# Splitting each layer's last two windows into four halves, and preparing the second graph stage's comparisons one window ahead

## The edit

Five things are changed. In each layer the last two windows become four of half the length (768 edges of each half), with 12 gathers each, and without the one-hot product that replaces one gather in a full window. In the second stage VectorE makes the one-hot matrices, targets and hot columns of a window during the window before, in pieces of four tiles; the merges stand at the head of PE's window, and a window's scatters wait for one merged group of eight tiles at a time. The node rows of both halves are turned by one product in place of two. PE turns all three groups of the next window's rows ahead of the last `add_up`. The skip path's features `xin` are loaded, and their bias is added, ahead of the first layer. The lists made at the start share SBUF with the sums.

```diff
+LAST = 4
+LW = NW - LAST // 2 + LAST
+FULLW = LW - LAST
...
-            src_n = sb("src_n", [ROWS, W], F32, c)
-            wgt_n = sb("wgt_n", [ROWS, W], F32, c)
-            hi_t = sb("hi_t", [ROWS, W], F32, c)
+            src_n, wgt_n, hi_t = (t[0:ROWS, :] for t in (den[0], den[1], num[0]))
...
+                    sp.wait_ge(pads_ok, 6)
+                    load_small_lists()
                     ...
+                    sp.dma_start(xin[0:N // NT, :, :].rearrange("p t d -> p (t d)"),
+                                 x.rearrange("(p t) d -> p (t d)", t=NT)).then_inc(fx_in, 16)
...
# GpSimd, layers
+                    def window(g, i, l, b, gt=GT, small=None):
+                        if small is None:
+                            g_.wait_ge(idx_in[b], 32 * (l * FULL_PAIRS + i + 1))
+                            g_.sem_inc(gather_go, 1)
+                        for k in range(NG * gt):
+                            if k % gt == 0 and (small is None or k == 0):
+                                g_.wait_ge(z_ps, NG * g + (k // gt + 1 if small is None else NG) - NG * 2 + Z0)
                                 g_.sem_inc(gather_go, 1)
+                            for h in range(1 if k == 0 and small is None else 0, 2):
+                                g_.indirect_dma_start(xg[b][:, k if small is None else K // 2 + k, h, :], None, h_tab[:, :], ...
...
+                        for s in range(LAST):
+                            window(l * LW + FULLW + s, FULL_PAIRS + s // 2, l, s % 2, GT // 2, s)
...
# TensorE, layers
+                        for s in range(LAST):
+                            forward(g0 + FULLW + s, FULL_PAIRS + s // 2, l, s % 2, GT // 2)
+                            back(g0 + FULLW + s - 1, (s - 1) % 2, GT // 2 if s else GT)
+                        back(g0 + LW - 1, 1, GT // 2)
...
# VectorE, ahead of the layers
+                    v.memset(idx_last[:, :, :, :], 0).then_inc(pads_ok, 1)
+                    v.memset(xin[96:P, :, :], 0.0).then_inc(pads_ok, 1)
                     ...
+                    v.wait_ge(fx_in, 16)
+                    v.tensor_tensor(xin[:, :, :], xin[:, :, :], linbs.unsqueeze(1).broadcast_to([P, NT, D]), ALU.add
+                                    ).then_inc(lin_ok, 1)
...
# VectorE, layers
+                        for s in range(LAST):
+                            window(l * LW + FULLW + s, FULLW + s, FULL_PAIRS + s // 2, l, s % 2, W // 2)
...
# GpSimd, second stage
                     def scatter(w, b, first=False):
-                        g_.wait_ge(v_sb, NB * (w + 1) + V0)
-                        g_.sem_inc(scat_go, 1)
                         g_.wait_ge(tgt_ok, w + 1 + T0)
                         g_.sem_inc(scat_go, 1)
                         for t_ in range(ST):
+                            if t_ % TB == 0:
+                                g_.wait_ge(v_sb, NB * w + t_ // TB + 1 + V0)
+                                g_.sem_inc(scat_go, 1)
...
# TensorE, second stage
                         for j in range(GT):
-                            for h in range(2):
-                                ins = pe.matmul(heads_bank[h * D:(h + 1) * D, j * P:(j + 1) * P],
-                                                hd[b][:, h, g * GT + j, :], ident[:, :], start=True, stop=True)
+                            ins = pe.matmul(heads_bank[:, j * P:(j + 1) * P], hd[b][:, g * GT + j, :, :].rearrange("p h d -> p (h d)"),
+                                            ident[:, :], start=True, stop=True)
...
                     def window(w, b, nxt):
                         for n in range(XT - 1):
+                            if n < NB:
+                                merge(w, b, n)
+                            if n < NG and nxt is not None:
+                                heads_of(w + 1, nxt, 1 - b, n)
                             add_up(w, b, n)
-                            if n < 2 and nxt is not None:
-                                heads_of(w + 1, nxt, 1 - b, n + 1)
-                            if n > 0 and n <= NB:
-                                merge(w, b, n - 1)
-                        for q in range(XT - 2, NB):
-                            merge(w, b, q)
-                        if nxt is None:
-                            add_up(w, b, XT - 1)
-                            return
-                        rows_of(w + 1, 1 - b, 0)
-                        rows_of(w + 1, 1 - b, 1)
+                        if nxt is not None:
+                            for g in range(NG):
+                                rows_of(w + 1, 1 - b, g)
                         add_up(w, b, XT - 1)
-                        rows_of(w + 1, 1 - b, 2)
...
-                        heads_of(2 * i + 2, i + 1, 0, 0)
                         window(2 * i + 1, 1, i + 1)
-                        heads_of(2 * i + 3, i + 1, 1, 0)
...
# VectorE, second stage
-                    v.memset(xin[:, :, :], 0.0).then_inc(fclr, 1)
...
-                    v.wait_ge(fx_in, 16)
-                    v.tensor_tensor(xin[:, :, :], xin[:, :, :], linbs.unsqueeze(1).broadcast_to([P, NT, D]), ALU.add
-                                    ).then_inc(lin_ok, 1)
-                    v.wait_ge(lin_ok, 1)
...
                     def window(w, i, b, nxt):
-                        link = Chain(v, m_step, w * MS)
-                        hots(w, i, b, link)
+                        link = Chain(v, m_step, (w + 1) * MS)
                         for n in range(XT):
                             spread_out(w, b, n)
-                            if n < NG and nxt is not None:
+                            if nxt is None:
+                                continue
+                            if n < NG:
                                 spread(w + 1, 1 - b, n)
-                            if 0 < n <= NB:
-                                compare(w, i, b, n - 1, link)
-                        targets(w, b, link)
+                            compare(w + 1, nxt, 1 - b, n, link)
+                            if n == NG:
+                                hots(w + 1, nxt, 1 - b, link)
+                        if nxt is not None:
+                            targets(w + 1, 1 - b, link)
```

More of the change, by code:

```diff
@@ L528, in gnn, with landed_in, xg_count @@
             BU = 2 * NG
-            Z0, U0, L0, M0, S0, BP0, BS0, A0, D0, X0 = 2 * NG, NG, 2, 2, 2, 2 * BU, BU + 1, 2, 1, 1
-            PAIRS = NW // 2
+            idx_last_in = sem("idx_last_in")
+            LAST_LISTS = sum(E - h * HALF - FULLW * W - s * W // 2 > 0 for s in range(LAST) for h in range(2))
+            Z0, U0, L0, M0, S0, BP0, BS0, A0, D0, X0 = 2 * NG, NG, 2, 2, 2, 2 * BU, BU + 1, 2, 1, 2
+            PAIRS = LW // 2
+            FULL_PAIRS = FULLW // 2
+            def landed_in(gt, gr):
+                return 16 * (2 * gt - (gt == GT and gr == 0))
+            def xg_count(l, i, gt, gr):
+                big, small = landed_in(GT, gr), landed_in(GT // 2, gr)
+                before = big * i if gt == GT else big * FULL_PAIRS + small * (i - FULL_PAIRS)
+                return l * (big * FULL_PAIRS + small * (LAST // 2)) + before + landed_in(gt, gr)
             with nc.Block() as block:
@@ L555, in load, with load_small, load_small_lists, store_small @@
                                          .partition_broadcast(D)).then_inc(rp_in[b], 16)
+                    def load_small(g, s, b):
+                        sp.wait_ge(z_ps, NG * g + NG - NG * 2 + Z0)
+                        at_ = FULLW * W + s * W // 2
+                        for h in range(2):
+                            kept = min(max(E - h * HALF - at_, 0), W // 2)
+                            n, begin = (kept // (K // 2), h * HALF + at_) if kept else (P, 0)
+                            piece = slice(begin, begin + n * K // 2)
+                            sp.dma_start(ea[b][0:n, h, 0:K // 2, :], edge_attr[piece, :].rearrange("(p k) f -> p k f", k=K // 2)
+                                         ).then_inc(ea_in[b], 16)
+                        sp.wait_ge(max_ok, g + 1)
+                        sp.wait_ge(l_ok, g + 1)
+                        sp.sem_inc(load_go, 1)
+                        for h in range(2):
+                            begin = h * HALF + at_
+                            sp.dma_start(rp[b][h * D:(h + 1) * D, 0:W // 2 + 1], run_pen[begin:begin + W // 2 + 1]
+                                         .partition_broadcast(D)).then_inc(rp_in[b], 16)
+                    def load_small_lists():
+                        for s in range(LAST):
+                            at_ = FULLW * W + s * W // 2
+                            for h in range(2):
+                                n = min(max(E - h * HALF - at_, 0), W // 2) // (K // 2)
+                                if n:
+                                    sp.dma_start(idx_last[0:n, s, h, :], src[h * HALF + at_:h * HALF + at_ + n * K // 2]
+                                                 .rearrange("(p k) -> p k", k=K // 2)).then_inc(idx_last_in, 16)
```

(123 more changed lines are left out.)

194 lines of the change are left out of this document (92 added, 102 removed).

## The program it belongs to

```python
def _genconv(x, src, dst, ea, W1, b1, lg, lb, W2, b2, t):
    m = jax.nn.relu(x[src] + ea) + EPS
    logits = m * t
    mx = jax.ops.segment_max(logits, dst, num_segments=N)
    e = jnp.exp(logits - mx[dst])
    denom = jax.ops.segment_sum(e, dst, num_segments=N)
    alpha = e / denom[dst]
    agg = jax.ops.segment_sum(m * alpha, dst, num_segments=N)
    h = agg + x
    h = h @ W1 + b1
    h = jax.nn.relu(_ln(h, lg, lb))
    return h @ W2 + b2
...
h = jnp.maximum(_layernorm(x, axis=-1), 0.0)
x = x + _L0_gnn_ref(h, edge_index, edge_attr_64, ...)   # four layers of _genconv, then x @ linW + linb
h = jnp.maximum(_layernorm(x, axis=-1), 0.0)
msgs = h[dst] * edge_weight[:, None]                     # _L1_gnn_ref
x = x + jax.ops.segment_sum(msgs, src, num_segments=N)
```

## Baseline

| | us |
|---|---|
| median of 3 runs | 9116.6 |
| lowest, highest | 9104.78, 9132.19 |
| the profiled execution's own time | 9119.99 |
| its span in the trace | 9118.3 |

### Its profile

The page is one execution under the profiler, slowest core; times in us unless marked ns, Lnnn a source line. Parts: engine busy times, 40 slices in busy tenths (PEclk is TensorE's granted clock), DMA queues, the critical chain, the costliest instruction groups (busy, mean ns, idle before and its releaser), DMA issues. The chain is left out here.

```text
span 9118.3 us, 145874 instructions
## 1 busy us (share of the span) xinstructions
PE 7211.9 (79%) x49486; PEld 5650.6 (62%) x49486; DVE 7133.3 (78%) x8415; ACT 3282.2 (36%) x4800; POOL 6604.7 (72%) x6251
## 2 busy tenths in 40 slices
PE   4888888778888877878888688888866888888886
PEld 3777667666777666767777577767754444444443
DVE  6888888778888877888888688888875877878876
ACT  1444444444444444444444444444441101111100
POOL 5777777577777766777777577777754777777776
PEclk9999999889999988999999789999987999999998
DMA  4444444334444433444444244444434545554444
GB/s 151 130 130 130 130 125 125 101 109 130 130 130 130 129 115 93 124 128 130 130 130 129 84 127 126 125 130 130 130 103 91 90 77 90 90 89 86 84 87 81
DMA packets 837185, 1043.45 MB, mean 114 GB/s; under 512 B 556069, under 2 KB 589483, under 8 KB 835319
## 3 DMA queue, kind: packets, MB, share of 16 engines
q1 hardware_dynamic: 517474, 821.52, 27.0%
q0 software_dynamic: 315712, 217.45, 15.2%
q10 hardware_dynamic: 3916, 3.40, 0.2%
HBM read 604.41 MB, written 437.38 MB: 114 GB/s over the span
## 5 line engine op out<-in xcount | busy, mean ns | idle before, releaser
L629 POOL DMA_INDIRECT xg<-h_tab,idx x4968 | 4760.3, 958 | 1629.1 <-issue 1597.0
L1193 POOL DMA_INDIRECT acc<-vm,tgt x1026 | 1597.7, 1557 | 571.8 <-issue 508.3
L662 PE MATMUL zl<-src_hot,h_cur 128*64 128x128 f32 x17280 | 1972.7, 276 | 0.0
L662 PEld LDWEIGHTS zl<-src_hot,h_cur 128*64 128x64 f32 x17280 | 1920.6, 139 | 30.7 <-issue 10.1
L786 ACT ACTIVATE u<-zl,attrB 128x512 f32<-128x512 f32 x648 | 757.0, 1168 | 2495.2 <-PE zl L662 1754.0
L886 DVE TENSOR_TENSOR src_hot<-rx,node 128x2560 f32<-128x2560 f32 x432 | 1200.2, 2820 | 199.9 <-PE rx L655 199.9
L894 DVE TENSOR_TENSOR_SCAN rx<-rp,carry,zl 128x1536 f32<-128x1536 bf16 x216 | 739.1, 3422 | 515.9 <-ACT zl L790 515.9
L1270 PE MATMUL zl<-spreadz,lo_hot 128*128 128x512 f32 x1620 | 892.7, 695 | 291.0 <-DVE spreadz L1456 291.0
L685 PEld LDWEIGHTS zl<-ident,xg 128*128 128x128 f32 x5184 | 702.1, 201 | 659.4 <-DMA xg<-h_tab,idx 446.5
L1456 DVE TENSOR_TENSOR spreadz<-turn,hi_hot 128x2560 f32<-128x2560 f32 x270 | 762.5, 2824 | 282.3 <-ACT gh L1336 247.3
L685 PE MATMUL zl<-ident,xg 128*128 128x128 f32 x5184 | 749.3, 291 | 272.2 <-DMA xg<-h_tab,idx 271.4
(11 more groups left out here) (260 smaller groups left out, 8282.8 us busy)
## 6 DMA issues: line engine op xcount, KB each, us to landing
sums<-st_all SPq DMA_DIRECT2D x432, 768.0 KB
ea<-in_edge_attr_dram SPq DMA_DIRECT2D x432, 384.0 KB
rp<-run_pen SPq DMA_DIRECT2D x436, 192.1 KB
srcB<-src_flat SPq DMA_DIRECT2D x108, 768.0 KB
xg<-h_tab,idx POOLq DMA_INDIRECT x4968, 2.4
run_head<-zeros SPq DMA_DIRECT2D x216, 192.0 KB
hd<-run_head SPq DMA_DIRECT2D x108, 384.0 KB, 6.2
run<-run_pen SPq DMA_DIRECT2D x108, 192.0 KB
```

Of the source, the lines that this page charges most:

```text
L629: g_.indirect_dma_start(xg[b][:, k, h, :], None, h_tab[:, :], bass.IndirectOffsetOnAxis(ap=idx[b][:, h, k:k + 1], axis=0)).then_inc(xg_in[ ...
L662: ins = pe.matmul(ps[0][0:D, 0:P], h_cur[:, t_, :], src_hot[:, t_, :], start=False, stop=True, skip_group_check=True)
L1193: g_.indirect_dma_start(acc[i][:, :], bass.IndirectOffsetOnAxis(ap=tgt[b][:, t_:t_ + 1], axis=0), vm[b][:, t_, :], None, compute_op=ALU.ad ...
```

## Measured

Faster: a run takes 1.6% less time than it did.

The changed kernel took 8967.3 us (8963.6 to 8968.0) and the kernel before 9112.7 us: ratio 0.9839, interval 0.9828 to 0.985. The profiled span is 8963.2 us against 9118.3, 155.1 us shorter.

The account below looks back on a forecast made before the run. No engine was taken to fill the second-stage window; PE's and DVE's new order gave 37.0 us, above POOL's 35.2 us floor. Terms 108 + 23 + 40 = 171 us took 9116.6 to 8945 us, range 8865 to 9025.

Parts of the forecast that it names:

- The second stage's window: Second stage: scatters begin at the window's head, rows turned before the last add-up; 39.0 to 37.0 us, 108 us in all.
- What DVE then waits for: Second-stage window: first head product stands behind last add-up and first merge on PE, so DVE's first scan waits some 3 us.
- POOL's floor: Second-stage window: POOL's scatters need 35.2 us, the new floor; reached in full it would give 8850 us.
- The overlap of the last scatters with the last window: End of the second stage: last scatters run beside the last window and not behind it, about 23 us more won.
- The layers: Layer ends: gap from POOL's last gather 34.1 to 21 us, less 2.5 us for gathers; about 10 us each, 40 in all.
- The skip features: Load that held DVE 14.94 us: some 13 us go, about the same comes back ahead of the first layer.

## Afterwards

### Why the prediction was right, and where its reason was not

The kernel was forecast at 8945 us, 171 us less than the 9116.6 us of before, between 8865 and 9025; it took 8967.3 us. The sum stood on four terms.

**The second stage's window: right in size, wrong in most of its cause.** The window was forecast to fall from 39.0 to 37.0 us because DVE no longer stands at its head while rows are turned and copied. It fell from 39.34 to 37.49 us in the mean, 98 us over 53 windows, the largest part of the outcome. The failed step is the reading that the 39.0 us belonged to the old order: 1.6 us of them were products of PE that ran at the lower clock level (1.2 GHz) while DVE waited for them. In the kernel before a window took about 37.45 us plus what its first and fourth add-up lost in this way: nothing in 19 windows, about 1.6 us in six, of which the window that was read is one, and 3.0 to 3.4 us in 28. The kernel before, with PE's waits filled by eight products of zeros a window and nothing else changed, ran these windows at a granted clock of 1.00, took 37.43 us for a window and 9012.7 us in all, 92.5 us less than its plain form beside it (9105.2 us).

So the main cause is this: in the old order the lower level cost 1.9 us a window in the mean (39.34 less 37.43), and the new order leaves less of it on products that DVE waits for. Its windows are 37.2 and 37.9 us in turn, at granted clocks of 0.97 and 0.94, where the old ones were 37.5 and 40.8 at 0.95 and 0.92. Two windows of the changed kernel, and PE's last row turn and last add-up at the end of each:

```profile
7985.61:8022.83 37.22, 31.10 (x124) 18.03 (x123) 31.93 (x81) 4.31 (x7) 30.15 (x20) 0.97 0.55 92
```

```profile
8022.83:8060.69 37.86, 33.72 (x126) 18.70 (x126) 31.88 (x82) 4.31 (x7) 29.27 (x20) 0.94 0.51 90
```

```profile
8020.84 1.11 PE L1324 MATMUL turn<-ident,hs 128*128 128x128 f32 x4 [0.33 <-ACT gh L1399]
8021.74 3.93 PE L1341 MATMUL zl<-spreadz,lo_hot 128*128 128x512 f32 x6
...
8059.11 0.66 PE L1324 MATMUL turn<-ident,hs 128*128 128x128 f32 x4 [0.33 <-ACT gh L1399]
8059.61 2.74 PE L1341 MATMUL zl<-spreadz,lo_hot 128*128 128x512 f32 x6
```

The lower level has not left the chain: at the end of about every second window it falls on the last row turn and the last add-up (1.11 and 3.93 us in place of 0.66 and 2.74). DVE then waits 0.43 us in place of 0.02 ahead of the next first spread, and 4.45 us in place of 3.26 ahead of the first scan. Without these two waits either window would take about 36.8 us, an estimate (37.22 less 0.41; 37.86 less 1.19, and 0.13 that the second scan then waits longer). By it the lower level costs the new order 0.7 us a window where it cost the old one 1.9 us; the difference of 1.2 us is about two thirds of the gain of 1.85 us. The order as such is worth the other third, some 0.6 us (37.43 against 36.8). That the forecast of 2.0 us came out is therefore partly luck. The new order at a clock of 1.00 throughout was not tried. Why the stretches fall on the same add-ups for up to five windows and then move is not shown by these traces either: a wait of 2.3 us stands at the head of the short windows of before too, and there the add-up behind it runs at the upper level (2.4 GHz).

The page "TensorE: Matmul & The Clock Gate" of the Trainium skill, section "HAM oscillation — how this bites in real kernels", describes waits between bursts of products that send the array back to half rate, so that the next burst starts there. The waits in that section are for DMAs and longer than those here. The long windows of before agree (4.40 and 4.54 us in place of 2.84 us behind waits of 2.34 and 2.29 us); the short windows show that such a wait alone does not settle it.

**What DVE then waits for: right.** The forecast had DVE's first scan wait some 3 us for a head product (PE's turning of the next window's node rows) behind the last add-up and the first merge. It waits 3.3 us where the last add-up runs at the upper level and 4.5 us where it does not. The chain is longer than it was drawn, though. With only the first head product moved ahead of its merge the wait went to the second scan, and the window stayed at 37.50 us; with all three moved ahead it fell to 36.31 us and the kernel to 8906.0 us. The bound is the round from the last add-up over PE's next products to the second scan, and from there over DVE's work back to the last add-up.

**POOL's floor: right as a floor, no part of the gain.** POOL needs 35.2 us a window and still waits 3 us for a merge. With the scatters waiting for all three merges again, the window stayed at 37.52 us and the kernel took 9 us more, 8976.3 us. The overlap of the last scatters with the last window was forecast at 23 us; from the last window's first spread to the end the traces show 21.3 us less. With the scatters waiting for all three merges 11.3 us of these are left, so the wait for one merged group at a time is worth 10 us; the rest came with the other parts of the change, which were not undone one by one.

**The layers: right, a little less.** The gap behind a layer's last gather was forecast to fall from 34.1 to 21 us and fell to 22.9 us; less two more gathers of 1.26 us that is 8.7 us, and the layers show 8.1 us each (24.4 over three) in place of 10. Forecast were 40 us in all; the traces show about 32, if the first layer won as much as the others. The half windows were not tried by themselves.

**The skip features: right.** 13 us were to be won at the second stage's start and about as much lost ahead of the first layer. 15.3 us were won, and some 12 us lost, by difference: the first layer comes out 4.0 us longer where the others are 8.1 us shorter. With DVE waiting 25.5 us for the load in front of the first window the wait was moved and hardly reduced.

The joined head products were no term of the sum, and with two products for one again the kernel took 8965.8 us, the same.

By the traces the terms are 98 + 21 + 32 + 15 - 12 = 154 us, of 155.1 us. That they add up proves nothing of the layers and the skip features one by one, since the 32 and the 12 us were split with the help of the other layers.

### What to carry to other kernels

Before a period is explained, list it for every round of the loop, with the granted clock of each: a mean between kinds of rounds explains nothing, and here the difference between the kinds, 3.3 us, was larger than the whole gain of 1.85 us a window. A wait of TensorE can cost twice, once as a wait and once as slow products behind it, and filling the waits with products of zeros, short enough not to delay anything, tells the two apart; the trace shows whether the filling delayed anything. When a product is moved ahead and its wait only turns up at the next operation, the bound is the whole round and not that wait: move all of its kind, or none.

### What the runs showed of the hardware

Eight products of zeros a window, some 5 us of added PE work, made the kernel before 92.5 us faster (9105.2 to 9012.7 us). With 13 of them the clock stood at 1.00 as well, but the products themselves came late, and the time was that of the plain kernel (9113.7 us against 9113.0): a gain and a loss of the same size, which only the trace shows apart.
